# Column strips for the projection's norm sums, and a new place for the first loads of attention

## The diff under test

The norm sums are now four matmuls with the same 128x32 matrix, each into its own 32 rows of `psT`, so that nothing accumulates, and the maxima are taken over 128 rows. They are issued between side 0 and side 1 of the next chunk's products (for the last chunk, behind its own products), and VectorE's bound stands between `q_lo` of side 0 and `q_lo` of side 1. The ones are filled as 2x512 and loaded as a broadcast by SyncE in the phase ahead of attention, and ScalarE's queue issues the first team's offsets.

```diff
+STRIP_W = 32
-        heads_of = keep.sb("heads_of", [P, 4, 2 * H], BF16)
-        norms = keep.sb("norms", [2 * H, NCH])
+        heads_of = keep.sb("heads_of", [P, STRIP_W], BF16)
+        norms = keep.sb("norms", [P, NCH])
...
+                def norm_sums(n, s):
+                    pe.wait_ge(squared[s], n * 2 + 2)
+                    for m in range(4):
+                        strip = slice(m * STRIP_W, (m + 1) * STRIP_W)
+                        last = nc.tensor.matmul(psT[strip, 0, :], heads_of[:], square[:, m], start=True, stop=True,
+                                                skip_group_check=True)
+                    last.then_inc(summed[s], 1)
...
                     for side in range(2):
+                        if side == 1 and prv is not None:
+                            norm_sums(*prv)
...
-                    if nxt is not None:
-                        pe.wait_ge(lo_done[nxt[1]], nxt[0] + 1)
-                    else:
-                        pe.wait_ge(bounded[prv[1]], prv[0] + 1)
-                    pe.wait_ge(squared[s], n * 2 + 2)
-                    for m in range(4):
-                        last = nc.tensor.matmul(psT[0:2 * H, 0, :], heads_of[:, m], square[:, m],
-                                                start=(m == 0), stop=(m == 3))
-                    last.then_inc(summed[s], 1)
+                    if nxt is None:
+                        norm_sums(n, s)
...
-                    V.tensor_reduce(norms[:, bass.ds(n * 2 + s, 1)], psT[0:2 * H, 0, :], AX_X, ALU.max)\
+                    V.tensor_reduce(norms[:, bass.ds(n * 2 + s, 1)], psT[:, 0, :], AX_X, ALU.max)\
...
-                    if prv is not None:
-                        bound(*prv)
                     for side in range(2):
+                        if side == 1 and prv is not None:
+                            bound(*prv)
                         dve.wait_ge(q_hi[s], n * 2 + side + 1)
...
-        ones = ph.sb("ones", [GUARD, HALVES, SEQ])
+        ones = ph.sb("ones", [GUARD, CH])
...
-                    sp.dma_start(ks[s][to:to + GUARD].bitcast(F32), ones[:]).then_inc(ones_set, 16)
+                    sp.dma_start(ks[s][to:to + GUARD].bitcast(F32).rearrange("r g (c t) -> r (g c) t", t=CH),
+                                 bcast(ones[:], 1, [GUARD, HALVES * BCH, CH])).then_inc(ones_set, 16)
+
+        def load_queries(sp):
+            load_parts(sp, 0, slice(0, 1), first[0], 0)
+            load_values(sp, 0, slice(0, 1), first[0])
+            load_ones(sp)
...
             def _(sp):
-                load_ones(sp)
-                load_guard(0)
                 for c in range(1, BCH):
                     load_heads(sp, 0, slice(c, c + 1), first[c])
...
             def _(act):
+                load_guard(act, 0)
                 for u in range(ALL_UNITS):
```

More of the change, by code:

```diff
@@ L210, in _ @@
                                         base=0, pattern=[[-1, P]], channel_multiplier=1).then_inc(made, 1)
-                for m in range(4):
[L213 to L222, removed]
+                own = heads_of[:, 0:P // HD]
+                nc.gpsimd.memset(own, 1.0).then_inc(iz, 1)
+                pool.wait_ge(iz, 3)
+                nc.gpsimd.affine_select(out=own, in_=own, compare_op=ALU.is_ge, fill=0.0, base=0,
+                                        pattern=[[-HD, P // HD]], channel_multiplier=1).then_inc(iz, 1)
+                pool.wait_ge(iz, 4)
+                nc.gpsimd.affine_select(out=own, in_=own, compare_op=ALU.is_ge, fill=0.0, base=HD - 1,
+                                        pattern=[[HD, P // HD]], channel_multiplier=-1).then_inc(iz, 1)
+                pool.wait_ge(iz, 5)
                 pool.wait_ge(made, 4)
@@ L517, in find_maxima @@
         ph = Phase(nc, ctx, "max")
-        greatest = ph.sb("greatest", [2 * H, 1])
-        row = ph.sb("row", [1, 2 * H])
-        bounds = ph.sb("bounds", [1, H])
+        greatest = ph.sb("greatest", [P, 1])
+        row = ph.sb("row", [1, P])
+        bounds = ph.sb("bounds", [1, P // 2])
         bound = ph.sb("bound", [1, 1])
@@ L558, in _ @@
                 dve.wait_ge(row_turned, 1)
-                V.tensor_copy(row[:], pst[0:1, 0:2 * H]).then_inc(step, 1)
+                V.tensor_copy(row[:], pst[0:1, :]).then_inc(step, 1)
                 dve.wait_ge(step, 2)
-                V.tensor_tensor(bounds[:], row[:, 0:H], row[:, H:], ALU.mult).then_inc(step, 1)
+                V.tensor_tensor(bounds[:], row[:, 0:P // 2], row[:, P // 2:], ALU.mult).then_inc(step, 1)
                 dve.wait_ge(step, 3)
@@ L571, in _ @@
                 pe.wait_ge(step, 1)
-                nc.tensor.transpose(pst[0:1, 0:2 * H], greatest[:], ident[0:2 * H, 0:2 * H]).then_inc(row_turned, 1)
+                nc.tensor.transpose(pst[0:1, :], greatest[:], ident[:]).then_inc(row_turned, 1)
             @block.sync
@@ L753, in load_heads @@
             load_values(eng, team, cols, done)
[L755 to L760, removed]
         def load_ones(sp):
@@ L766, in load_ones, with load_keys @@
                     to = h * STRIP + SROWS
-                    sp.dma_start(ks[s][to:to + GUARD].bitcast(F32), ones[:]).then_inc(ones_set, 16)
+                    sp.dma_start(ks[s][to:to + GUARD].bitcast(F32).rearrange("r g (c t) -> r (g c) t", t=CH),
[4 more added lines that the diff above has]
+            load_ones(sp)
+        def load_keys(act):
+            load_parts(act, 0, slice(0, 1), first[0], 1)
         def fill_ones(pool):
@@ L809, in masked_to, with load_guard @@
             return u // NU * masked_by[-1] + masked_by[u % NU]
+        def load_guard(eng, team):
+            s, b = team % 2, team // TEAMS
+            rows = guard[b, team % TEAMS].rearrange("(g h) r t -> h r g t", g=HALVES)
+            for h in range(2):
+                to = h * STRIP + SROWS
+                eng.dma_start(qs[s][to:to + GUARD].bitcast(F32), rows[h]).then_inc(loaded[s], 16)
         def wait_from_one(eng, sem, n):
@@ L858, in _ @@
                     load_heads(sp, team, slice(0, BCH), loaded[team % 2])
-                    load_guard(team)
+                    load_guard(sp, team)
                     if team == 1:
```

## What the kernel has to compute

```python
h = layernorm(x)
q, k, v = (heads(h @ w.T) for w in (w_q, w_k, w_v))        # 16 heads of 16
scores = where(mask, q @ k.T / sqrt(16), -inf)             # prefix of 196, then causal
x = x + layernorm(softmax(scores) @ v @ w_o.T + b_o)
g = layernorm(x)
cw = top-2 of softmax(g @ gate_w.T) (+ gate_b for the choice)
y = sum_e cw[e] * expert_e(g) + shared(g)                  # swiglu of a product of two projections
out = x + layernorm(y)
```

## Baseline

| what | value |
|---|---|
| time, median of 3 runs | 2568.82 us (2568.6 to 2572.62) |
| profiled execution, its time / its span | 2569.89 us / 2568.2 us |
| starts of the norm sums of two steps running | 125.24 us, 136.02 us |
| ScalarE's copy of a turned chunk (L429) | 1.02 us |
| end of the last layernorm statistic ahead of GpSimd's start at 137.55 us | 136.97 + 0.38 us |
| granted clock of TensorE, 50 to 200 us of the span | 1.00 |
| TensorE busy, 100 to 150 us of the span | 49.07 us |
| granted clock of TensorE, 210 to 243 us of the span | 0.50 |
| filling `ones` on GpSimd (L770), start and length | 205.80 us, 3.50 us |
| loads of `guard` ahead of attention (L849), start and length of the issue | 219.91 us, 2.52 us |

### One profiled run, no edit

The page is one execution under the profiler, slowest core; times in us unless marked ns, Lnnn a source line. Parts: engine busy times, 40 slices in busy tenths (PEclk is TensorE's granted clock), DMA queues, the critical chain, the costliest instruction groups (busy, mean ns, idle before and its releaser), DMA issues. The chain is left out here.

```text
span 2568.2 us, 39245 instructions
## 1 busy us (share of the span) xinstructions
PE 2162.8 (84%) x14181; PEld 1312.0 (51%) x14181; DVE 1410.2 (55%) x2291; ACT 1698.8 (66%) x2057; POOL 435.6 (17%) x553
## 2 busy tenths in 40 slices
PE   5995999999999999999767548999999999996000
PEld 4772333333333333333255437888888888885000
DVE  4662222222222222222168667898888888885677
ACT  4664999999999999999746424555555555553000
POOL 2111000000000000000023246760000000001675
PEclk9997999999999999999989768999999999998555
DMA  5876655555555555553046445764444544442566
GB/s 194 295 278 145 99 86 88 86 87 88 87 83 87 87 88 86 87 87 83 26 148 220 139 172 200 241 239 172 180 162 167 183 164 169 173 164 102 186 215 206
DMA packets 207224, 375.49 MB, mean 146 GB/s; under 512 B 18680, under 2 KB 141688, under 8 KB 197752
## 3 DMA queue, kind: packets, MB, share of 16 engines
q1 hardware_dynamic: 161616, 301.10, 43.4%
q0 software_dynamic: 15632, 43.01, 5.6%
q10 hardware_dynamic: 29856, 29.76, 3.5%
HBM read 230.01 MB, written 143.65 MB: 145 GB/s over the span
## 5 line engine op out<-in xcount | busy, mean ns | idle before, releaser
L937 ACT ACTIVATE att_prob<-att_scores 128x1024 f32<-128x1024 f32 (+2 forms) x1152 | 1022.7, 1046 | 45.0 <-PE att_scores L889 37.9
L908 PE MATMUL att_out<-att_prob,att_va 128*32 128x512 f32 (+3 forms) x5120 | 593.2, 544 | 14.8 <-DVE att_prob L969 14.8
L889 PE MATMUL att_scores<-att_qs,att_ks 50*128 50x512 f32 (+3 forms) x2560 | 471.0, 434 | 21.7 <-DMA att_qs<-guard 20.1
L969 DVE SCALAR_TENSOR_TENSOR att_prob<-att_prob,att_tri 128x512 f32<-128x512 f32 x224 | 144.8, 688 | 615.5 <-ACT att_prob L937 615.4
L889 PEld LDWEIGHTS att_scores<-att_qs,att_ks 50*128 50x128 f32 x2560 | 213.6, 185 | 505.5 <-ACT att_prob L937 429.3
L1518 PE MATMUL moe_ps<-moe_xt_hi,moe_w_hi 128*128 128x512 f32 x896 | 357.4, 399 | 9.1 <-issue 5.6
L1518 PE MATMUL moe_ps<-moe_xt_lo,moe_w_hi 128*128 128x512 f32 x896 | 351.8, 393 | 0.0
L1518 PE MATMUL moe_ps<-moe_xt_hi,moe_w_lo 128*128 128x512 f32 x896 | 351.5, 392 | 0.0
L1713 POOL DMA_INDIRECT comb_yy<-rows_out,keep_slot x128 | 133.4, 1042 | 687.2 <-PEq L1704 635.0
L1584 ACT ACTIVATE moe_h<-moe_ps,moe_wb 128x512 f32<-128x512 f32 x224 | 151.6, 677 | 108.3 <-PE moe_ps L1518 89.2
L835 POOL DMA_DIRECT2D ctx_scr<-att_cout x64 | 48.2, 753 | 1004.5 <-DVE att_cout L987 964.1
(11 more groups left out here) (194 smaller groups left out, 2964.0 us busy)
## 6 DMA issues: line engine op xcount, KB each, us to landing
moe_wraw<-w_experts SPq DMA_DIRECT2D x56, 1412.0 KB
qk_parts<-proj_qk SPq DMA_DIRECT2D x64, 512.0 KB, 3.9
moe_xin<-rows_in SPq DMA_DIRECT2D x56, 512.0 KB
rows_out<-moe_y ACTq DMA_DIRECT2D x56, 512.0 KB
att_qs<-qk_parts SPq DMA_DIRECT2D x180, 128.0 KB
att_ks<-qk_parts SPq DMA_DIRECT2D x180, 128.0 KB
rows_in<-att_zeros SPq DMA_DIRECT2D x16, 1280.0 KB, 20.5
proj_xin<-x SPq DMA_DIRECT2D x16, 512.0 KB
```

Of the source, the lines that this page charges most:

```text
L889: last = nc.tensor.matmul(pss[e % SBUFS][:, h, at:at + CH - q0], ks[s][rows, half, kt * P:(kt + 1) * P], qs[s][rows, half, c * CH + q0:(c ...
L908: last = nc.tensor.matmul(pso[k % 2][strip, q0:], va[team % 2][:, kt, strip], prob[u % PBUFS][:, h, at:at + CH - q0], start=(kt == 0), sto ...
L937: nc.scalar.activation(prob[u % PBUFS][:, half * 2:half * 2 + 2, start:], pss[e % SBUFS][:, :, start:], ACT.Exp, scale=HD ** -0.5)\
L969: V.scalar_tensor_tensor(block, block, GREATEST, bcast(mask[:], 1, [P, TEAM, w]), op0=ALU.min, op1=ALU.mult).then_inc(masked, 1)
```

## Measured

New time over old: 1.0064, so slower.

The changed kernel took 2587.49 us (median of 10 runs, 2582.34 to 2595.94) against 2572.6 us for the kernel before (10 runs, 2567.85 to 2574.52). The ratio is 1.0064, with a 95% interval of 1.005 to 1.0078: slower, inside the range given. (A ratio here is stated with its own interval; it can differ a little from the quotient of the two medians, 1.0058.) The profiled execution took 2589.41 us, its span is 2587.4 us.

A forecast was written before the change was run, and what follows sets the result against it. The prediction took TensorE to bound the projection before the change and a cycle through the late reduction after it. From 2568.8 us, +19 for the projection and -3.5 for attention's start gave 2584 us, range 2570 to 2591.

The forecast's parts named there:

- The cycle: Projection: the late reduction closes a round from `xt_lo` through `q_lo` of side 0 and the turn, 6.88 + 5.37 = 12.25 us.
- The size of the loss in the steps: Projection: 14 steps with a chunk behind and one ahead grow by 1.47 us each, +20.6 us.
- The last step: End of the projection: gains about 1.5 us, as TensorE begins it sooner and its last sums are short.
- The strips: Projection: the four norm sums, inside the products, take an estimated 0.3 us instead of 1.02 us per step.
- The strongest way to the other side: Projection: late reduction doesn't hold the turn, 15 steps lose 1 us each, 2550 us; faster by over 0.2% had chance 0.12.
- TensorE is the bound: Projection of the kernel before: TensorE sets the pace, 49.07 us busy of 50, a step every 10.78 us.
- the other case: Projection: the turn waits for the late reduction, so a step grows by about 1.5 us; slower by over 0.2% had chance 0.80.
- The start of attention: Attention's first matmul: offsets on ScalarE's queue land about 4 us sooner, ones hold the phase before by about 1 us: -3.5.
- The clock: Projection: TensorE keeps over 80% of a step, so its granted clock stays at 1.00.
- The sum: Whole kernel: 2568.8 + 19 - 3.5 = 2584 us.

## Review

### Why the prediction was right, and where it was off

**The main cause.** VectorE's reduction of the norm sums was put behind the first half of its `q_lo` work, and TensorE's next turn into `psT` waits for that reduction. TensorE waited for it 25.3 us in 14 turns (no such wait is in the trace before), and a projection step grew from 10.78 to 12.33 us. With the reduction alone put back to the start of the step, and all else of the change kept, the kernel took 2559.65 us, 0.9956 (0.9938 to 0.9973) of the kernel before; with the reduction alone moved late in the old kernel it took 2591.83 us, 1.0095 (1.007 to 1.012). So the place of the reduction accounts for the whole loss of the change, 1.0064 (1.005 to 1.0078), and the rest of the change gives a little back.

**The cycle.** The prediction said that the late reduction closes a cycle: `xt_lo`, statistics, GpSimd's offset, normalizing, `q_hi`, `q_lo` of side 0, reduction, turn, ScalarE's copy, `xt_lo`. It put the round at 12.25 us. Measured it is 12.33 us: 6.97 us from the end of `xt_lo` to `q_lo`, then 1.82 to the end of the reduction, 0.15, a turn of 1.06, ScalarE's copy of 1.02, `xt_lo` of 1.23 and two hand-overs of 0.04. The wait cannot simply be dropped, because the turned chunk is written over the sums that the reduction reads. The Trainium skill, in "PSUM — Partial Sum Buffer" under "PSUM bank collisions raise a hardware error", says that a TensorE write and a VectorE read on the same bank and quadrant at once are an error and have to be kept apart by semaphores; no run here tries that.

**The size of the loss in the steps.** The forecast was 14 steps of +1.47 us, +20.6 us. From the second to the last `xt_lo`, 14 steps, the trace has 150.37 us before and 172.83 us after: +22.5 us. The mechanism was right and the term 8% short. Of the missing 1.9 us, 0.6 us is the old step, which is 10.74 us and not 10.78 when taken over those 14; 1.1 us comes from two steps of the new kernel, of 12.93 and 12.68 us, in which TensorE's clock had fallen (see below); the other twelve take 12.27 us each, against the 12.25 us forecast.

**The last step.** A gain of 1.5 us was expected, and it was 1.17 us.

**What was missed.** The forecast had no term for the start of the kernel. The smaller matrix of ones takes fewer GpSimd operations, so the zeros of the offsets are issued at 3.55 us instead of 5.62 us, the loads of the first chunks follow 8.42 us behind them (8.13 us before), and the projection begins 1.8 us sooner. Of that, 0.83 us went again in the first step. But that step scatters: from the first to the second `xt_lo` it is 10.81 us in the trace of the kernel before and 12.01 us in that of the kernel with the moved loads alone, whose projection is the same code.

**The strips.** The estimate for them was 0.3 us, and they take 0.40 us against 1.02 us for the accumulated sums. The Trainium skill, in "TensorEngine Tiling (Array Packing)" under "Theoretical Speedup", gives up to 4 times for a dimension of 32 or less. The trace has 2.6 times here for the four together.

**The strongest way to the other side.** The prediction gave 2550 us for the case in which the late reduction doesn't hold the turn and each of 15 steps loses 1 us. That price was too good. With the reduction back at the start of the step, a step takes 10.41 us on average and not 9.8, because a second cycle lies right below the old step: `q_lo` again comes 6.88 us after the end of `xt_lo`, and both halves of `q_lo` (2.35 us) and `xt_lo` (1.21 us) follow on VectorE, all in a row. "TensorE is the bound", by its 49.07 us busy of 50, was thus only just true: the other cycle is 0.3 us shorter than the old step of 10.74 us. TensorE's own part was priced too high as well. Here are 13 steps before, and then 13 with the strips and the early reduction (busy time of PE, PEld, DVE, ACT, POOL, then the granted clock, DMA share and GB/s):

```profile
48.39:187.99 139.60, 136.81 (x782) 110.99 (x781) 90.55 (x170) 87.88 (x118) 21.30 (x52) 1.00 0.80 286
```

```profile
47.60:182.95 135.35, 130.79 (x781) 106.96 (x780) 90.73 (x171) 86.20 (x118) 21.34 (x52) 1.00 0.85 295
```

That is 10.52 and 10.06 us busy per step. By these times a step could not have gone below 10.06 us even with TensorE as the only limit, 0.7 us under the old one. This step of the reasoning failed; it did not touch the forecast, which rested on the other case.

**The start of attention.** Expected: -3.5 us, with the offsets about 4 us sooner and about 1 us lost ahead of it; these two terms make -3, so half a microsecond of the forecast had no source. Both were too small. In the trace the first matmul comes 5.4 us sooner after the start of its block (4.33 against 9.72 us), and the phase ahead is 2.3 us longer, with four issues of ones, 3.48 us on SyncE's queue, now inside it: -3.05 us. With the moved loads alone the phase ahead was 2.3 us longer too and the stretch 2.5 us shorter, but the kernel took 2569.25 us, 0.9999 (0.9984 to 1.0014) of the kernel before. So a gain of this size can be read in the trace and isn't shown by the measured time. The Trainium skill, on its page "Trainium Kernel Development and Optimization" under "Key Constraints", says that issuing DMAs from several engines saves only the sequencers' issue time. The trace agrees: 5.0 of the 5.4 us are issue time, since the offsets' issue on ScalarE's queue starts 0.01 us after the block does, where it had stood 3.2 us behind the issues of the ones, and it takes 0.76 us where it took 2.52 us on SyncE's queue. Why it is shorter there stays open.

**The clock.** This step missed. The granted clock was expected to stay at 1.00, since TensorE keeps over 80% of a step. It did keep that much: 42.02 us busy in the 50 from 100 to 150 us, against 49.07 before, and in that stretch the clock stayed at 1.00. But over 30 to 190 us it was 0.97 on average. Four times in the projection it fell to 0.50, for 3 to 4 us each time: near 72, 96, 171 and 195 us, each time within about 1 us of the start of a turn for which TensorE had idled 2.2 to 2.3 us. Other turns with such a wait, such as the one at 145.61 us after 2.32 us, were not followed by a fall. One of the falls, from the timeline and in windows of 1 us (columns as above):

```profile
95.86 1.68 PE L281 MATMUL proj_psT<-keep_ident,proj_xn 128*128 128x128 f32 x8 [2.30 <-DVE keep_norms L481]
```

```profile
95.00:96.00 1.00, 0.14 (x2) 0.17 (x2) 1.00 (x3) 0.00 (x0) 0.00 (x0) 1.00 1.06 375
96.00:97.00 1.00, 1.00 (x7) 1.00 (x7) 0.85 (x1) 0.00 (x0) 0.00 (x0) 0.58 0.98 350
97.00:98.00 1.00, 1.00 (x7) 1.00 (x6) 0.00 (x0) 0.42 (x1) 0.00 (x0) 0.50 1.01 385
98.00:99.00 1.00, 1.00 (x6) 1.00 (x6) 0.37 (x1) 1.00 (x2) 0.00 (x0) 0.50 1.02 371
99.00:100.00 1.00, 1.00 (x9) 1.00 (x8) 1.00 (x2) 1.00 (x2) 0.00 (x0) 0.72 1.02 379
```

Two of the falls caught the turn, which then took 1.68 and 1.49 us instead of 1.06, and these are the two long steps; the others cost nothing that the steps show. The clock is not the cause of the loss, though: with the reduction alone moved late in the old kernel, it stayed at 1.00 from 40 to 215 us and the step was still 12.28 us.

**The sum.** Forecast 2584 us, measured 2587.49 us. As a change, the forecast was +15.2 us, and the medians differ by 14.9 us. That this is so close is partly luck: the projection's steps cost 1.9 us more than forecast, the start of the kernel gave back 1.0 us that nobody had counted, and the two profiles differ by 19.2 us where the medians differ by 14.9. Of the 19.2 us, 4.4 come after attention, where nothing was changed; from the start of the last exponential to the end of the span the five traces have between 1297.7 and 1305.9 us, so no cause is looked for in it.

### What to carry to other kernels

Before a small operation is moved in an engine's order, ask what waits for it in the next round, and add up the whole round through it; here an operation of 0.68 us cost 1.5 us per step by standing behind a wait of 4 us. Put such an operation where its engine idles anyway and its input is just ready. A busy share of 98% doesn't prove a single bound: add up the longest cycle through the other engines, since the step can't get shorter than that however fast the busy engine becomes. Read the granted clock over the whole stage and not in one stretch of it.

### What the runs showed of the hardware that was not expected

TensorE's clock fell to 1.2 GHz for 3 to 4 us, four times within the projection of the changed kernel, after waits of 2.2 to 2.3 us in steps of which it was busy for over 80%; after other waits as long it stayed at 2.4 GHz.

The clock also came back to 2.4 GHz at different times after the same start of attention. In windows of 10 us from the first scores (busy time of PE, PEld, DVE, ACT, POOL, then the granted clock, DMA share and GB/s), the kernel before has

```profile
226.40:236.40 10.00, 9.39 (x40) 3.55 (x40) 2.73 (x4) 7.12 (x8) 0.00 (x0) 0.50 0.48 152
236.40:246.40 10.00, 10.00 (x66) 3.63 (x64) 1.38 (x3) 7.11 (x8) 0.90 (x1) 0.68 0.73 162
```

and the kernel before with the late bound alone, whose start of attention is the same code, has

```profile
249.40:259.40 10.00, 9.39 (x44) 3.44 (x48) 2.73 (x4) 7.23 (x9) 0.00 (x0) 0.53 0.57 154
259.40:269.40 10.00, 9.84 (x88) 3.53 (x86) 2.51 (x5) 9.85 (x12) 0.90 (x1) 1.00 0.75 159
```

Both had waited about 20 us before. The other three traces have 0.50 to 0.55 in the first 10 us and 0.99 or 1.00 in the next. At half the clock ScalarE, which bounds attention, gets its scores late: it is busy 7.11 us in the second window of the one and 9.85 us in that of the other, 2.7 us of difference, and that is the 2.9 us by which attention was longer. Why the clock came back later stays open.
